# Selective scan on one core: one group's input terms through a TensorE transpose, a second group's products with C on GpSimd

## What was changed

The groups get roles, and the scans run in another order: `VIA_PE` and `BY_POOL` interleaved block by block, then `ROW1`, then `ROW2`.

- Input terms of group `VIA_PE`: GpSimd's `delta * u` goes to DRAM, is loaded again, transposed by TensorE (6 transposes of 128 x 128) and copied to SBUF by ScalarE, so that position is the partition. The group's B is transposed too, into columns. ScalarE then multiplies with B as a per-partition scale (24 activations of 128 x 128 for each chunk), and TensorE transposes the results into PSUM (24 transposes for each chunk), from where the scan reads them. The decay of these scans goes to SBUF. Their start value is passed to the scan instead of being carried in an extra column. GpSimd makes 6 instead of 8 pairs of input terms for each chunk.
- Products with C: GpSimd takes groups `VIA_PE` and `BY_POOL` (4 instructions for each chunk, 2 before), VectorE `ROW1` and `ROW2` (4, 6 before).
- C for VectorE's products is spread by a float32 matmul from 32 rows (before: three bfloat16 parts, with their copies, subtractions and DRAM round trip; these go).
- `xs` has one buffer in place of two, `du4` one in place of two; the skip term reads its rows from a tile of its own. The steps of the prelude and the leads of the engines are laid anew.

```diff
-LEAD_SCAN = 8
+VIA_PE, ROW1, BY_POOL, ROW2 = 0, 1, 2, 3
+ORDER = [(VIA_PE, 0), (BY_POOL, 0), (VIA_PE, 1), (BY_POOL, 1), (VIA_PE, 2), (BY_POOL, 2), (VIA_PE, 3), (BY_POOL, 3),
+         (ROW1, 0), (ROW1, 1), (ROW1, 2), (ROW1, 3), (ROW2, 0), (ROW2, 1), (ROW2, 2), (ROW2, 3)]
+PAIRS = [(BY_POOL, 0), (BY_POOL, 2), (ROW1, 0), (ROW1, 2), (ROW2, 0), (ROW2, 2)]
+ROWS = [(ROW1, 0), (ROW1, 1), (ROW2, 0), (ROW2, 1)]
+POOL_TIMES = [(VIA_PE, 0), (BY_POOL, 0), (VIA_PE, 2), (BY_POOL, 2)]
+T_FILL_AT = {7: 0, 9: 1}
+LEAD_SCAN = 12
...
+        terms = psum_da[0][:, P:P + LC]
...
         @block.tensor
+            def t_fill(i, kc, e):
+
+                pe.wait_ge(s_dut, count(i, kc, 16, 16))
+                for tb in ((0, 1, 2, 3), (4, 5))[e]:
+                    ins = pe.transpose(psum_w[:, tb % 4 * P:(tb % 4 + 1) * P], du_t[:, tb * P:(tb + 1) * P], ident[:])
+                ins.then_inc(s_tf, 1)
...
+            def transposed(i, kc, b):
+
+                pe.wait_ge(s_scan, count(i, kc, DS, 2 * b - 1 + CREDIT))
+                for tb in range(TB):
+                    if b == 0:
+                        pe.wait_ge(s_tm, count(i, kc, TB, tb + 1 + CREDIT))
+                    ins = pe.transpose(terms[:, tb * P:(tb + 1) * P], dbu_t[:, tb, b, :, :].rearrange("t s q -> t (s q)"), ident[:])
+                ins.then_inc(s_tr, 1)
...
+                pe.matmul(psum_c[:, 0:HB], pick[e * NBC:(e + 1) * NBC, f // 2 * P:(f // 2 + 1) * P],
+                          crow[e * NBC:(e + 1) * NBC, a * HB:(a + 1) * HB], start=True, stop=True, tile_position=(e * NBC, 0)
+                          ).then_inc(s_c, 1)
...
         @block.scalar
             def decay(i, k):
...
+                if g == VIA_PE:
+                    act.wait_ge(s_scan, i * BODY + (k - 3 + CREDIT))
+                    act.activation(da[b % 2][:], delta4[kc % 2][:, b, :], ACT.Exp, scale=scale).then_inc(s_da, 1)
+                    return
...
+            def t_evacuate(i, kc, e):
+
+                act.wait_ge(s_tf, count(i, kc, 2, e + 1 + CREDIT))
+                s = slice(e * WIDE, min((e + 1) * WIDE, LC))
+                act.activation(du_t[:, s], psum_w[:, 0:s.stop - s.start], ACT.Identity).then_inc(s_tv, 1)
+
+            def t_terms(i, kc, tb):
+
+                j, c = parity(kc)
+                if tb == 0:
+                    act.wait_ge(s_tr, count(i, kc, DB, CREDIT))
+                    act.wait_ge(s_bt, i * (SEQS * 2) + (kc // CH * 2 + c // 2 + 1 + CREDIT))
+                if tb in (0, 4):
+                    act.wait_ge(s_tv, count(i, kc, 2, tb // 4 + 1 + CREDIT))
+                for s in range(SG):
+                    ins = act.activation(dbu_t[:, tb, :, s, :], du_t[:, tb * P:(tb + 1) * P].rearrange("t (b q) -> t b q", q=32),
+                                         ACT.Identity, scale=b_col[:, j, c * TB + tb, s:s + 1])
+                ins.then_inc(s_tm, 1)
...
+            def step(i, k, on):
+                if on(k + LEAD_DA):
+                    decay(i, k + LEAD_DA)
+                q = k + LEAD_SCAN
+                r, kc = q % DS, q // DS + 1
+                if r >= 8 and on(kc * DS):
+                    if r - 1 in T_FILL_AT:
+                        t_evacuate(i, kc, T_FILL_AT[r - 1])
+                    if r < 8 + TB:
+                        t_terms(i, kc, r - 8)
...
         @block.gpsimd
             def body(i, last):
...
+                for kc in range(CHUNKS):
+                    input_terms(i, kc, 3)
+                    times_c(i, kc, 0)
+                    times_c(i, kc, 1)
+                    times_c(i, kc, 2)
+                    input_terms(i, kc, 4)
+                    input_terms(i, kc, 5)
+                    times_c(i, kc, 3)
+                    if not (last and kc + 2 >= CHUNKS):
+                        product(i, kc + 2)
+                    if not (last and kc + 1 >= CHUNKS):
+                        for f in range(3):
+                            input_terms(i, kc + 1, f)
...
         @block.vector
             def scan(i, k):
...
+                if g == VIA_PE:
+                    dve.wait_ge(s_tr, count(i, kc, DB, b + 1 + CREDIT))
+                    dve.tensor_tensor_scan(hk[:, 1:LC + 1], da[b % 2][:], terms, hk[:, LC:LC + 1] if c else 0.0, ALU.mult, ALU.add
+                                           ).then_inc(s_scan, 1)
+                    return
...
             def step(i, k, on):
                 q = k + LEAD_SCAN
-                r, q0 = q % DS, q - q % DS
-                early = isinstance(i, int) and i == 0 and q0 == 0
+                r, kc = q % DS, q // DS
+                early = isinstance(i, int) and i == 0 and kc == 0
+                if r in (0, 2, 4, 6) and not early:
+                    times_c(i, kc - 1, r // 2)
                 if on(q):
                     scan(i, q)
-                if r in (1, 3) and not early:
-                    times_c(i, q0 - DS, 3, r // 2)
-                if r == 5 and not early:
-                    gate(i, q0 - DS)
-                if r > 8 and r % 2 and on(q):
-                    times_c(i, q0, (r - 5) // 4, r // 2 % 2)
+                if r == 7 and not early:
+                    gate(i, kc - 1)
```

More of the change, by code:

```diff
@@ L170, in nth, with count @@
             return FILLS.index(e) + 1 + CREDIT
+        def count(i, kc, per, add):
+            return i * (CHUNKS * per) + (kc * per + add)
         def bodies(eng, body):
@@ L216, in spill @@
[L216 to L229, removed]
+                sp.dma_start(xs[0:DM, 3 + t:3 + t + LC], d["xn"][bass.ds(n * DM, DM), t:t + LC]).then_inc(s_xs[c], 16)
@@ L252, in bc_in_dram @@
[L252 to L268, removed]
@@ L270, in b_load, with in_dram, bc_in_dram, copy_delta4 @@
-            def b_load(i, k):
-                j, c, g, _ = where(k)
-                wait_for(sp, bc_in_dram(i, k), (s_dbu, i * (BODY // 2) + ((k - DS + RUN) // 2 + CREDIT)))
+            def in_dram(done, i, kc, n=16):
+                return done, i * (SEQS * n) + (kc // CH + 1) * n
+            def bc_in_dram(i, kc):
+                e = kc % CH // 2
+                return in_dram(s_spill_bc[e], i, kc, 16 * BC_PIECES[e])
+            def copy_delta4(i, kc):
+                j, c = parity(kc)
+                wait_for(sp, in_dram(s_spill_d[c], i, kc), (s_da, count(i, kc, DS, CREDIT - DS)))
+                for b in range(SG):
+                    sp.dma_start(delta4[kc % 2][32 * b:32 * b + 32, :, :],
+                                 d["spill"][0, j, :, c * LC:(c + 1) * LC].rearrange("(b q) t -> q b t", q=32)
+                                 ).then_inc(s_delta4[kc % 2], 16)
@@ new lines, in copy_du4, with reload_du @@
+            def copy_du4(i, kc, e):
+                j, c = parity(kc)
+                wait_for(sp, in_dram(s_spill_u[c], i, kc), (s_dbu, count(i, kc, NP, e - 1 + CREDIT)))
+                for b in range(SG):
+                    sp.dma_start(du4[32 * b:32 * b + 32, 2 * e:2 * e + 2, :],
+                                 d["spill"][1, j, 2 * e * 32:(2 * e + 2) * 32, c * LC:(c + 1) * LC].rearrange("(b q) t -> q b t", q=32)
+                                 ).then_inc(s_du4[e], 16)
+            def reload_du(i, kc):
+                j, c = parity(kc)
+                wait_for(sp, in_dram(s_spill_u[c], i, kc), (s_tm, count(i, kc, TB, CREDIT)))
+                sp.dma_start(du_t[:], d["spill"][1, j, :, c * LC:(c + 1) * LC]).then_inc(s_dut, 16)
@@ L274, in b_load @@
+            def b_load(i, kc, g):
+                j, c = parity(kc)
+                used = max(p for p, (gp, _) in enumerate(PAIRS) if gp == g) + 1
+                wait_for(sp, bc_in_dram(i, kc), (s_dbu, count(i, kc, NP, used - NP + CREDIT)))
                 for b in range(SG):
@@ new lines, in load_rows @@
+            def load_rows(i, kc):
+                j, c = parity(kc)
+                e = kc % 2
+                wait_for(sp, bc_in_dram(i, kc), (s_c, count(i, kc, 4, CREDIT - 4)))
+                sp.dma_start(crow[e * NBC:(e + 1) * NBC, :], d["bc_spill"][j, :, c * LC:(c + 1) * LC]).then_inc(s_crow[e], 16)
+            sp.wait_ge(s_pad, 2)
+            for c in range(CH):
+                load(0, c)
+            for kc in range(2):
+                skip_rows(0, kc)
+            spill_d(0, 0, 0)
@@ new lines, in _ @@
+            spill_bc(0, 0, 0)
+            spill_u(0, 0)
+            reload_du(0, 0)
+            copy_delta4(0, 0)
+            for e in range(2):
+                copy_du4(0, 0, e)
+            for g in (BY_POOL, ROW1, ROW2):
+                b_load(0, 0, g)
+            for g in (VIA_PE, BY_POOL):
+                c_load(0, 0, g)
+            load_rows(0, 0)
+            spill_d(0, 0, 1)
+            spill_bc(0, 0, 1)
+            spill_d(0, 0, 2)
+            sp.wait_ge(s_z, UPS + CREDIT)
@@ L303, in step @@
+            for c in range(CH):
+                load(1, c)
             def step(i, k, on):
                 q = k + LEAD_SCAN
-                r = q % DS
-                if r % RUN == 2 and on(q - 6 + DS):
```

(188 more changed lines are left out.)

376 lines of the change are left out of this document (180 added, 196 removed).

## The computation

```python
xz = einsum('bld,ed->ble', xc, in_proj_w)            # 64 -> 128 + 128
xm, z = split(xz, 2)
u = silu(conv_b + causal_conv4(xm, conv_w))
dt_raw, Bm, Cm = split(einsum('bld,ed->ble', u, x_proj_w), [4, 20])   # 4, 16, 16
delta = softplus(einsum('blr,dr->bld', dt_raw, dt_proj_w) + dt_proj_b)
A = -exp(A_log)
def step(h, inp):
    d_t, B_t, C_t, u_t = inp
    dA = exp(d_t[:, :, None] * A)
    h = dA * h + d_t[:, :, None] * B_t[:, None, :] * u_t[:, :, None]
    y = einsum('bds,bs->bd', h, C_t)
    return (h, y)
y = scan(step) + u * D_p
out = einsum('bld,md->blm', y * silu(z), out_proj_w) + skip_scale * xc
```

## Baseline

| | before |
|---|---|
| median of 3 | 20634.94 us (20628.57 to 20643.65) |
| profiled execution | 20635.09 us, span 20633.3 us |
| VectorE busy | 17645.7 us (86%) |
| GpSimd busy | 15968.9 us (77%) |
| TensorE busy | 15358.4 us (74%) |
| ScalarE busy | 11475.0 us (56%) |

### Profiler output for the unedited kernel

One profiled execution on the slowest core, in us unless ns is written; L12 is line 12 of the kernel. 1 busy time (PEld: TensorE's weight loads), 2 busy tenths in 40 slices (PEclk: granted clock), 3 DMA queues, 4 the chain that ended last, 5 costly groups with the idle time before them and its releaser, 6 DMA issues. The chain is left out here.

```text
span 20633.3 us, 235759 instructions
## 1 busy us (share of the span) xinstructions
PE 15358.4 (74%) x59692; PEld 5861.5 (28%) x59692; DVE 17645.7 (86%) x14540; ACT 11475.0 (56%) x16181; POOL 15968.9 (77%) x5612
## 2 busy tenths in 40 slices
PE   5567766667676777777667766677776699989999
PEld 3311111111111111111111111111111355556666
DVE  4399999999999999999999999999999322248988
ACT  6656666666666666666666666666666211125555
POOL 3399999999999999999999999999999433314444
PEclk8766666666666666666666666666666799999999
DMA  3377777777777777777777777777777233323333
GB/s 162 144 179 174 179 177 176 177 174 179 178 175 178 174 179 178 175 180 174 178 178 175 178 174 179 177 175 178 175 180 176 89 110 114 109 83 114 112 113 111
DMA packets 1422037, 3296.41 MB, mean 160 GB/s; under 512 B 293106, under 2 KB 516101, under 8 KB 1377285
## 3 DMA queue, kind: packets, MB, share of 16 engines
q1 hardware_dynamic: 1420548, 3279.76, 60.9%
HBM read 2555.89 MB, written 700.71 MB: 158 GB/s over the span
## 5 line engine op out<-in xcount | busy, mean ns | idle before, releaser
L662 POOL TENSOR_TENSOR dbu<-du,bb 128x1536 f32<-128x1536 f32 x3072 | 10534.1, 3442 | 1023.1 <-DVE h L766 1003.3
L766 DVE TENSOR_TENSOR_SCAN h<-psum_da,dbu 128x768 f32<-128x768 f32 (+1 forms) x6144 | 10475.7, 1740 | 193.4 <-ACT psum_da L572 167.5
L572 ACT ACTIVATE psum_da<-delta,a_neg 128x768 f32<-128x768 f32 x6144 | 5516.9, 903 | 5005.3 <-DVE h L766 4953.4
L773 DVE TENSOR_TENSOR h<-h,psum_c 128x1536 f32<-128x1536 f32 x2304 | 3976.4, 1726 | 1.0 <-PE psum_c L409 1.0
L426 PE MATMUL psum_y<-h,fold 128*32 128x384 f32 x24576 | 3650.7, 704 | 1.4 <-DVE h L773 1.1
L409 PE MATMUL psum_c<-parts,pick 96*128 96x384 bf16 x2304 | 997.1, 433 | 3284.3 <-DVE h L773 3283.4
L670 POOL TENSOR_TENSOR h<-h,cb 128x1536 f32<-128x1536 f32 x768 | 2438.3, 3175 | 0.0
L1235 PE MATMUL proj_psum<-proj_y,proj_w 128*128 128x384 f32 x6144 | 1991.3, 487 | 17.2 <-ACT proj_y L1312 17.2
L409 PEld LDWEIGHTS psum_c<-parts,pick 96*128 96x128 bf16 x2304 | 233.3, 101 | 5578.5 <-DVE h L773 5484.9
L1279 DVE SCALAR_TENSOR_TENSOR proj_xin<-proj_psum,proj_bias,proj_xin 128x768 f32<-128x768 f32 x192 | 195.4, 1018 | 1550.2 <-PE proj_psum L1235 1507.5
L417 PE MATMUL psum_y<-u,diag_d 128*128 128x384 f32 x1536 | 1113.2, 879 | 531.6 <-DVE z L781 531.6
(11 more groups left out here) (240 smaller groups left out, 20401.5 us busy)
## 6 DMA issues: line engine op xcount, KB each, us to landing
delta<-delta_spill SPq DMA_DIRECT2D x1536, 384.0 KB, 6.9
du<-delta_spill SPq DMA_DIRECT2D x1536, 384.0 KB, 12.5
bb<-bc_spill SPq DMA_DIRECT2D x6144, 96.0 KB, 2.5
delta_spill<-delta SPq DMA_DIRECT2D x384, 384.0 KB, 2.7
delta_spill<-du SPq DMA_DIRECT2D x384, 384.0 KB, 3.2
cb<-bc_spill SPq DMA_DIRECT2D x1536, 96.0 KB, 2.4
xs<-normed_input SPq DMA_DIRECT2D x640, 192.0 KB, 3.3
norm_x<-in_x SPq DMA_DIRECT2D x64, 1152.0 KB
```

The costliest lines, as they stand in the source:

```text
L572: act.activation(psum_da[k % DA_RING][:, 1:LC + 1], delta4[k // DS % 2][:, b, :], ACT.Exp, scale=a_neg[:, g * DB + b:g * DB + b + 1]).then ...
L662: pool.tensor_tensor(dbu[k // 2 % DBU_RING][:, :, 1:LC + 1], du4[k // DS % 2][:, b:b + 2, :], spread(bb[g][:], 2, LC), ALU.mult).then_inc( ...
L766: dve.tensor_tensor_scan(hk[:, t:LC + 1], psum_da[k % DA_RING][:, t:LC + 1], dbu[k // 2 % DBU_RING][:, k % 2, t:LC + 1], 0.0, ALU.mult, AL ...
L773: dve.tensor_tensor(h[:, g * DB:(g + 1) * DB, t:t + HB], h[:, g * DB:(g + 1) * DB, t + 1:t + 1 + HB], spread(psum_c[:, 0:HB], DB, HB), ALU ...
```

## Measured

Slower: a run takes 6.8% more time than it did.

The changed kernel takes 22043.56 us (median of 4, 22040.99 to 22052.93) against 20636.32 us before: ratio 1.0683, 95% interval 1.0666 to 1.07. It is slower by 1,407 us, 3.7 us for each of the 384 chunks. The forecast was 19,750 us.

A forecast was written before the change was run, and what follows sets the result against it. The prediction took VectorE to bound the scan stage, busy 1959 of 2000 us. It summed 20635 - 1325 (products removed) + 450 (waits) to about 19,760 us, and predicted 19,750 us, range 19,330 to 20,450.

The forecast's parts named there:

- VectorE loses 3.45 us a chunk: Scan stage: VectorE drops two products with C per chunk, 2 x 1.726 us; over 384 chunks 1325 us, scans staying as they were.
- GpSimd fits with its new mix: GpSimd loses two pairs of input terms (6.89 us), gains two products (6.35 us): from 36.4 to some 35 us a chunk.
- ScalarE gains 7.5 us for the terms and comes to some 32 us a chunk: ScalarE: 24 activations at about 0.31 us plus two evacuations of about 1.1 us raise 24.0 us to some 32.
- VectorE waits 1 to 2 us a chunk for ScalarE, 450 us in all: Last eight scans: two decay buffers let ScalarE lag little, so VectorE waits 1 to 2 us a chunk, about 450 us.
- TensorE's transposes add a few tenths: TensorE: some 32 added transposes, 4 to 8 us a chunk, mostly hidden behind VectorE's work; a few tenths a chunk added.
- The terms cost time because they lie beside the last eight scans: ScalarE fits on average, but its 8.6 us of new work lies where VectorE has only about 15 us of work.
- the strongest rival: ScalarE's and TensorE's in-order waits add up with GpSimd to over 4 us a chunk: about 20,850 us; chance of slower 0.13.

## Looking back

### Why the prediction was wrong

**Main cause.** The change added 24 activations of 128 columns a chunk to ScalarE, some 7.6 us, and VectorE waits for ScalarE's results at a distance of one or two scans. With 18 of the 24 left out the kernel took 20,844 us instead of 22,044, so they cost 1,199 us, most of the 1,407 by which the change is slower. VectorE's waits for softplus and the decays fell with them from 3.5 to 1.5 us a chunk. The same step saved 1,183 us in a kernel whose convolution fills were cut short, and 1,064 us in one whose scans did not wait for TensorE (and were slower for another reason): three pairs agree. Idle activations in their place, added to the kernel before, cost 755 us. Against the 19,310 us that VectorE's shorter work alone would have given by the forecast, the change missed by 2,734 us, and these 1,199 are the largest part that is shown.

**VectorE loses 3.45 us a chunk.** The two products went, but the engine's busy time fell by 2.7 us only, from 38.3 to 35.6 us a chunk. The scans, which the forecast left as they were, got longer: those with a start value from a tile take 1.81 us against 1.74 before, an estimate of 0.2 us a chunk, and the rest of the difference was not taken apart. The term was 0.7 us too large, some 290 us over 384 chunks.

**GpSimd fits with its new mix.** Right: forecast some 35 us a chunk, measured 34.7. VectorE waited for its input terms 6.8 us in 2000, while GpSimd waited 243 us for VectorE.

**ScalarE gains 7.5 us for the terms and comes to some 32 us a chunk.** Right in size: 388 ns for one, 1.28 us for four in a row, 30.8 us a chunk. The Trainium skill, "ScalarE: Activation LUTs", section "What ACT_TABLE_LOAD costs", gives a cost of its own for each pointer operand and an overlap of about 93 ns back to back; by this rule 128 columns with one pointer are an estimate of 386 ns, and the trace agrees with 387 median and about 300 from start to start. The idle activations of 32 partitions by 128 do not agree with the overlap: three of them took 1.21 us at 397 ns each.

**VectorE waits 1 to 2 us a chunk for ScalarE, 450 us in all.** This is the step that failed, and it is the size that was off: 18 of the 24 activations alone cost 1,199 us, 3.1 us a chunk. The decays, the one wait that was counted, cost 1.4 us a chunk, inside the bound. Softplus was left out, though it stands in the same queue behind the terms: 100.7 us in 47 chunks, 2.1 us each, up to 3.0 at once (before the change 17.7 us in 51 chunks, 0.35 each). With the transposes (2.7 by the last releaser), the folds and GpSimd, VectorE's idle time came to 7.0 us a chunk, where it had been 0.8.

**TensorE's transposes add a few tenths.** By the trace's last releaser they cost 2.7 us a chunk, because TensorE reaches them late. Taken away with the wait for them, they gave back 202 us, 0.5 us a chunk. So the forecast's figure is near what their removal gave, and far from what the waits in the trace show.

**The terms cost time because they lie beside the last eight scans.** The forecast put the wait down to this half of the chunk, with ScalarE at some 32 of 36 us on average. As the whole cause that is refuted: with 18 idle activations in the other half in place of 18 terms the kernel took 21,876 us. They were 7.1 us of ScalarE's time a chunk against 5.7, and cost 2.7 us of the chunk against 3.1, so the place keeps some weight. That other half holds the silu passes, 4.7 us each with their two table loads, and the chains between ScalarE and TensorE over one PSUM bank. Much of ScalarE's idle time in the trace is waiting for a decay buffer; that this is why it is not free for more work is argued, not shown.

**What was not the main cause.** Four instead of 24 transposes saved 152 us; no transposes and no wait for them 202; convolution fills cut to 16 columns 158. The trace puts the largest wait, 128 us of 2000 (2.7 us a chunk, over 1,000 us for the kernel), on these transposes, yet with that wait taken away others for the decays and folds grew to nearly the same sum. The cost read off a last releaser was five times what its removal gave. The removals are net of TensorE's clock, which was granted at 0.71 and 0.68 in the window without the transposes and at 0.76 with them; at an equal clock they might have saved more.

**What stays open.** With a quarter of the terms and short fills together 20,703 us were left, 1,393 over the 19,310. Some 290 of it is VectorE's own work, as said. Six activations, the copies of the transposed `du`, softplus and the shared bank are still in it, and no run took them apart. ScalarE's remaining six activations, at the rate of the 18, would be some 400 us, an estimate from 1,199 / 18. GpSimd's queue, the single `du4` and the new order of the prelude were not run alone. The side that was named as the strongest rival, waits of ScalarE and TensorE that add up with GpSimd to over 4 us a chunk, is nearest to what happened, but the kernel took 1,190 us more than its 20,850, and VectorE's waits for GpSimd were 0.1 us a chunk.

### What to carry to other kernels

Work taken off a full engine can be paid back if it goes to an engine whose results the full engine needs one or two instructions later. Here ScalarE, forecast at 32 of 36 us, had no free capacity: its queue is in order and the buffers between are two deep. Its busy share alone does not tell the cost: the kernel before with the added load had ScalarE busy 33 of 41 us and lost 755 us, while in the changed kernel, where it is busy 31 of 42.6, the terms lost more. List every result of the loaded queue that the full engine waits for, not just the nearest. And before a wait is blamed, remove it alone: where several chains come late together, the last releaser only names the one that was last.

### Unexpected of the hardware

A scan with the decay in SBUF and the terms in PSUM took 1.75 us, or 1.81 with a start value from a tile. With both operands in SBUF (the decay tile read twice) it took 1.75 to 4.51 us, 3.13 to 3.31 on average, while GpSimd's products with C went from 3176 to 3539 ns and its input terms from 3441 to 3607. So the PSUM operand keeps the two engines apart here. The Trainium skill, "SBUF — State Buffer", section "Who interferes with whom", says that a VectorE instruction with two SBUF inputs contends with a GpSimd instruction that reads SBUF; these runs agree. The same page, section "Summary: rules for kernel authors", adds that the later one waits until the earlier one has finished. No row here shows that directly, but a scan of 4.51 us is within 1.75 plus one product of 3.18.

TensorE's granted clock in the stretch rose from 0.66 to 0.76 of full speed, with busy time from 1424 to 1481 us; a fold took 647 ns by the mean instead of 707, so the added instructions were partly paid by the clock. In the kernel before with ScalarE's load, where TensorE was busy 1341 us, it stayed at 0.66. The granted clock does not follow the busy time alone: it was 0.68 with 1484 us busy and no transposes, 0.71 with 1579 us and the load in the other half, and 0.79 with 1569 us and a quarter of the terms.
